# Attention on one Trainium2 core: the first layer's scores as three products of high and low parts, split by GpSimd three steps ahead, and the local layers' corner blocks merged over two heads

## The diff under test

In the first layer the queries and keys are each split into a high part (fp32r) and the rest, and the scores are made by `split_mm` from them. ACT writes the keys' high part (two halves as before) and a full fp32 copy `k_s`, and the queries' full copy `q_s`; GpSimd makes the low part of the keys (two subtractions of 64x256), and of each query pair a high copy and a subtraction of 128x256. Scores are made three steps ahead with four buffers, so PE, ACT and DVE follow the order that the local rounds already have, the projections move to other steps, and the sinks are set once a group.

In the local rounds the key buffer gets 32 more columns per pair, a copy of keys 96 to 127 of the second head behind its own keys, one more ACT copy per half sequence. The second head's exponentials are laid ahead of the first's, so the two corners (32 keys each) lie side by side; for t = 1 one transpose and one product of 130 columns with `v_c` serve both. `v_c` holds the last 32 value rows of tile 0 of both heads, in a block pattern with zeros around it, put there by SP with two DMAs from `v_l` for each half sequence. The copy out of PSUM for t = 1 takes 288 contiguous columns, not 2x160. SP's waits and loads are put in another order around these DMAs.

```diff
-        k_c = turns[:, 1536:1536 + 4 * S].rearrange("p (o e s) -> p o e s", o=2, e=2)
-        q_c = turns[:, 1536 + 4 * S:1536 + 6 * S].rearrange("p (o s) -> p o s", o=2)
+        k_s = turns[:, 1536:1536 + S]
+        q_s = turns[:, 1536 + S:1536 + 3 * S].rearrange("p (o s) -> p o s", o=2)
+        q_hi, q_lo, k_0, k_1, k_2 = (qk_arena[:, n * 2 * S:(n + 1) * 2 * S].rearrange("p (o s) -> p o s", o=2) for n in range(5))
+        k_hi, k_lo = (k_0, xt_both[:, 1, :, 0:S]), (k_1, k_2)
...
-        A = Att("w_", GH, 2, 2)
-        B = Att("l_", LH, 3, 4)
+        A = Att("w_", GH, 3, 4, (2 * P, 4 * P))
+        B = Att("l_", LH, 3, 4, (2 * P, 2 * (P + LOCAL)), True)
...
-        A_SIDE = ((0, 3, 0), (2, 4, 0), (3, 0, 1), (4, 1, 1), (6, 2, 1))
-        A_TURN = ((0, 3, 0), (2, 4, 0), (4, 0, 1), (5, 1, 1), (6, 2, 1))
-        AX_AT, AV_AT = 3, (5, 7)
-        AZ_AT, AS_AT, AN_AT = 3, 4, 6
+        A_SIDE = ((0, 4, 0), (1, 0, 1), (3, 1, 1), (5, 2, 1), (7, 3, 1))
+        A_TURN = ((0, 4, 0), (3, 0, 1), (4, 1, 1), (5, 2, 1), (7, 3, 1))
+        AX_AT, AV_AT = 1, (5, 7)
+        AZ_AT, AS_AT, AN_AT = 3, 4, 7
...
-        A_SPANS, B_SPANS = ((0, P), (0, S)), ((0, P), (P - LOCAL, P + LOCAL))
+        A_SPANS, B_SPANS = ((P, 2 * P), (S, 2 * S)), ((P, 2 * P), (P + LOCAL, 2 * P + LOCAL))
...
+            def place_corners(z, it):
+
+                sp.wait_ge(lp_act.sem, lp_act.after(it * 2 + z, 5))
+                settle(sp)
+                for e in range(2):
+                    sp.dma_start(v_c[(2 - e) * LOCAL:(3 - e) * LOCAL, 4 * z:4 * z + 4, e * VW:(e + 1) * VW],
+                                 v_l[P - LOCAL:P, 0, HC * z:HC * z + HC, :].rearrange("p (q e) d -> p q e d", e=2)[:, :, e, :],
+                                 ).then_inc(v_moved[z].sem, 16)
...
             def double(l, c, place):
                 it = batch_number(l, c, 0)
                 fi, slot = chunk_of(l, c, place)
+                place_corners(1, it)
+                if place == "start":
+                    reload_wo(l, 1, it - 1)
                 if place != "first":
                     load_shifted(slot, fi, l_res.after(it, 0))
...
+                place_corners(0, it + 1)
+                place_corners(1, it + 1)
+                if place == "last":
+                    return
+                place_corners(0, it + 2)
+                if place == "end":
+                    reload_wo(l + 1, 0, it + 1)
...
+            def split_keys(it, odd):
+
+                pool.wait_ge(proj_done.sem, proj_done.after(it, 1))
+                pool.wait_ge(A.scores.sem, A.scores.after(it, -GH))
+                settle(pool)
+                nc.gpsimd.tensor_tensor(k_lo[odd][0:HD, 0, :], k_s[0:HD, :], k_hi[odd][0:HD, 0, :].bitcast(F32),
+                                        ALU.subtract).then_inc(k_half.sem, 1)
+                pool.wait_ge(k_half.sem, k_half.after(it, 1))
+                settle(pool)
+                nc.gpsimd.tensor_tensor(k_lo[odd][HD:P, 1, :], k_s[HD:P, :], k_hi[odd][HD:P, 1, :].bitcast(F32),
+                                        ALU.subtract).then_inc(qk_split.sem, 1)
...
+            def split_queries(it, p):
+
+                pool.wait_ge(proj_done.sem, proj_done.after(it, p + 2))
+                pool.wait_ge(A.scores.sem, A.scores.after(it, 2 * p - 2))
+                settle(pool)
+                nc.gpsimd.tensor_copy(q_hi[:, p % 2, :], q_s[:, p % 2, :]).then_inc(q_hi_done.sem, 1)
+                pool.wait_ge(q_hi_done.sem, q_hi_done.after(it, p + 1))
+                settle(pool)
+                nc.gpsimd.tensor_tensor(q_lo[:, p % 2, :], q_s[:, p % 2, :], q_hi[:, p % 2, :].bitcast(F32),
+                                        ALU.subtract).then_inc(qk_split.sem, 1)
+
+            def group(it, sinks, next_sinks, odd, then, rstd, rows):
+                split_queries(it, 3)
+                sinks_pool(pool, it, range(1, 2), sinks)
+                if then:
+                    split_keys(it + 1, 1 - odd)
+                sinks_pool(pool, it, range(2, 3), sinks)
+                if then:
+                    split_queries(it + 1, 0)
+                sinks_pool(pool, it, range(3, GP), sinks)
+                if then:
+                    split_queries(it + 1, 1)
+                rstd()
+                if then:
+                    sinks_pool(pool, it + 1, range(1), next_sinks)
+                    split_queries(it + 1, 2)
+                rows()
...
                         r = slice(HD * e, HD * e + HD)
-                        last = nc.scalar.activation(k_c[r, odd, e, :], bank[b][r, 0:S], ACT.Identity,
-                                                    bias=bk_c[r, bass.ds(g, 1)])
+                        nc.scalar.activation(k_hi[odd][r, e, :], bank[b][r, 0:S], ACT.Identity, bias=bk_c[r, bass.ds(g, 1)])
+                    last = nc.scalar.activation(k_s, bank[b][:, 0:S], ACT.Identity, bias=bk_c[:, bass.ds(g, 1)])
...
+                    if c % 2 == 0:
+                        last = nc.scalar.activation(kt_l[r, 4 * z:4 * z + 4, 2 * S:2 * S + LOCAL], turned[r, :, P - LOCAL:P],
+                                                    ACT.Copy)
...
-                        return nc.tensor.matmul(bank[B_S[t]][:, 0:2 * w].rearrange("p (e n) -> p e n", e=2),
-                                                q_c[:, p % 2, t * P:(t + 1) * P], k_c[:, (odd + ahead) % 2, :, 0:w],
-                                                start=True, stop=True)
+                        return split_mm(bank[B_S[t]][:, 0:2 * w].rearrange("p (e n) -> p e n", e=2),
+                                        (q_hi[:, p % 2, ts], q_lo[:, p % 2, ts]),
+                                        (k_hi[o][:, :, 0:w], k_lo[o][:, :, 0:w]))
...
             def tr(h):
...
                 for e in range(2):
-                    for k in range(t + 1):
-                        o, c = (e * (t + 1) + k) * P, (e * (t + 1) + t - k) * P
-                        last = nc.tensor.transpose(bank[B_T[t]][:, o:o + P], p_e[:, h % B.ring, c:c + P], ident[:, :])
+                    c = 0 if e == 1 else 2 * w - P
+                    last = nc.tensor.transpose(bank[B_T[t]][:, e * P:(e + 1) * P], probs[:, c:c + P], ident[:, :])
+                if t == 1:
+                    last = nc.tensor.transpose(bank[B_T[t]][:, 2 * P:3 * P], probs[:, P - LOCAL:2 * P - LOCAL], ident[:, :])
                 return last
...
+                if t == 1:
+                    if p % (LP // 2) == 0:
+                        moved = v_moved[p // (LP // 2)]
+                        pe.wait_ge(moved.sem, moved.after(it, 32))
+                    nc.tensor.matmul(bank[B_O][:, 2 * VW:4 * VW], p_t[:, t, 2 * P:3 * P], v_c[:, p, :], start=True, stop=False,
+                                     skip_group_check=True)
                 for e in range(2):
-                    for k in range(t + 1):
-                        c = (e * (t + 1) + k) * P
-                        last = nc.tensor.matmul(o_ps(e, t), p_t[:, t, c:c + P], v_l[:, t - k, 2 * p + e, :],
-                                                start=(k == 0), stop=(k == t))
+                    last = nc.tensor.matmul(o_ps(e, t), p_t[:, t, e * P:(e + 1) * P], v_l[:, t, 2 * p + e, :],
+                                            start=(t == 0), stop=True, skip_group_check=True)
```

More of the change, by code:

```diff
@@ L626, in double @@
                     load_w1(l + 1)
-                    for half in range(2):
-                        sp.wait_ge(B.y.sem, B.y.after(it + 1, (half + 1) * LP // 2))
-                        settle(sp)
-                        load_wo(l + 1, half)
+                if place in ("first", "start"):
+                    reload_qkv(l)
+                place_corners(0, it + 1)
[5 more added lines that the diff above has]
+                    reload_wo(l + 1, 0, it + 1)
                 if place == "start":
-                    reload_qkv(l)
                     sp.wait_ge(f_res.sem, f_res.after(fi, 2))
@@ L1003, in side @@
                             split_w1(l)
-                    att_act(act, B, it, span(B, first, last), B_SPANS, start, side, False,
-                            lambda i: fi is not None and i + e * LH in F_RELIEF)
+                    att_act(act, B, it, span(B, first, last), B_SPANS, start, side, False, none)
             shift_x(0, 0, False)
@@ L1620, in wo_of @@
                         return wo_l[:, p % LP, :]
-                    att_pe(pe, B, it, span(B, first, last), before, side, scores, tr, pv, wo_of)
+                    att_pe(pe, B, it, span(B, first, last), before, side, scores, tr, lambda h: pv(h, it), wo_of)
             for z in range(2):
```

173 lines of the change are left out of this document (99 added, 74 removed).

## The program it belongs to

```python
# first layer: 64 heads of 64, 8 key and value heads, window 128, sinks
scores = einsum('bhqd,bhkd->bhqk', q, k) / 8, masked to q >= k and q - k < 128
probs = softmax(concat([scores, sink]))[..., :-1]
x = layernorm(x + (probs @ v) @ Wo.T + bo)
# six rounds: 16 heads of 64, each query sees at most 32 keys back
q, k = rotary(l2norm(x_shifted @ Wq)), rotary(l2norm(x_shifted @ Wk))
x = softmax(8 * q @ k.T, masked to 0 <= i - j <= 32) @ v @ Wo + x
x = (a * gelu(gate)) @ W2 + b2 + x
x = layernorm(x_first + x)
```

## Baseline

| | |
|---|---|
| median of three runs | 3639.32 us (3637.88 to 3642.22) |
| the profiled execution | 3642.16 us, span 3640.2 us |
| PE, share of the span busy | 93% |
| ACT | 74% |
| DVE | 68% |
| POOL | 49% |
| mean granted TensorE clock | 0.985 |

### One profiled run, no edit

How to read it: one execution, slowest core, us unless ns; L and a number is a source line. 1 busy time by engine, 2 the same in 40 slices (tenths; PEclk the granted TensorE clock), 3 DMA queues, 4 the chain that set the end, 5 groups by cost and what they waited for, 6 DMA issues and landing times.

```text
span 3640.2 us, 93225 instructions
## 1 busy us (share of the span) xinstructions
PE 3385.2 (93%) x23496; PEld 2876.3 (79%) x23496; DVE 2477.2 (68%) x8983; ACT 2708.4 (74%) x6677; POOL 1786.8 (49%) x2082
## 2 busy tenths in 40 slices
PE   7999999999999699998999999999999999999996
PEld 6888888888888488877887878887887778887885
DVE  4666666566665577777777767776778767777775
ACT  5676766766766588887878878877788877887874
POOL 0000000000000577777677767776777777777672
PEclk9999999999999699999999999999999999999998
DMA  3001000010101000000000000000000000000000
GB/s 106 36 37 40 37 38 37 37 38 37 40 37 57 19 5 5 3 11 26 4 4 8 28 8 4 8 28 7 3 3 11 25 8 4 8 28 7 4 4 15
DMA packets 62375, 78.95 MB, mean 22 GB/s; under 512 B 30070, under 2 KB 41972, under 8 KB 60916
## 3 DMA queue, kind: packets, MB, share of 16 engines
q1 hardware_dynamic: 61940, 74.13, 5.9%
HBM read 24.85 MB, written 1.05 MB: 7 GB/s over the span
## 4 chain that ended last, share of the span: by engine, by line
PE 63%; issue 10%; POOL 9%; ACT 8%; DVE 7%; ACTq 1%; DMA 1%; DVEq 0%; POOLq 0%; SPq 0%
PE bank L1442 9%; PE bank L1415 9%; PE bank L1516 7%; PE bank L447 6%; PE bank L1499 5%; PE bank L1422 5%; PE bank L1326 4%; PE bank L1328 4%; PE bank L1327 4%; POOL r_s L770 3%; PE bank L1507 3%; PE bank L1491 3%; PE bank L439 3%; POOL rinv L772 2%; PE bank L1536 2%
## 5 line engine op out<-in xcount | busy, mean ns | idle before, releaser
L506 ACT ACTIVATE p_e<-s_m,row_min 128x128 f32<-128x128 f32 (+2 forms) x2560 | 954.3, 425 | 7.3 <-DVE row_min L463 2.9
L463 DVE CUSTOM_DVE_ANT_0 s_m<-bank,mask_l,q_neg 128x128 f32<-128x128 f32 (+1 forms) x1536 | 498.2, 361 | 376.3 <-PE bank L1499 352.3
L522 ACT ACTIVATE p_t<-bank 128x256 f32<-128x256 f32 (+2 forms) x1024 | 462.7, 452 | 353.4 <-PE bank L1422 244.5
L1516 PEld LDWEIGHTS bank<-v_both,p_t 128*128 128x128 f32 x4608 | 597.3, 192 | 119.2 <-ACT p_t L522 77.4
L772 POOL TENSOR_TENSOR rinv<-sfl,neg_half 128x8 f32<-128x8 f32 x384 | 682.8, 1778 | 0.0
L1516 PE MATMUL bank<-v_both,p_t 128*128 128x65 f32 x4608 | 613.6, 269 | 49.9 <-ACT p_t L522 38.6
L463 DVE CUSTOM_DVE_ANT_0 s_m<-bank,mask_w,sink_g 128x128 f32<-128x128 f32 (+1 forms) x1024 | 387.6, 415 | 398.0 <-PE bank L1415 396.7
L545 POOL TENSOR_TENSOR row_sink<-row_min,rows_b 128x4 f32<-128x4 f32 x256 | 50.9, 199 | 1075.0 <-DVE row_min L463 1075.0
L770 POOL TENSOR_TENSOR r_s<-turns 128x512 f32<-128x512 f32 x384 | 518.5, 1350 | 30.7
L1499 PE MATMUL bank<-f_arena 128*128 128x256 f32 (+1 forms) x1536 | 510.2, 414 | 14.1 <-issue 13.5
L1415 PE MATMUL bank<-turns 128*128 128x256 f32 (+1 forms) x1024 | 414.2, 486 | 0.2 <-issue 0.2
(11 more groups left out here) (153 smaller groups left out, 6943.2 us busy)
## 6 DMA issues: line engine op xcount, KB each, us to landing
w_stage<-wr_arena SPq DMA_DIRECT2D x40, 384.0 KB, 2.6
raw<-in_wqkv SPq DMA_DIRECT2D x7, 1536.0 KB, 6.1
w_stage<-wr_arena SPq DMA_DIRECT2D x40, 256.0 KB, 2.3
w_stage<-wg_arena SPq DMA_DIRECT2D x24, 384.0 KB, 2.6
w_stage<-wg_arena SPq DMA_DIRECT2D x24, 256.0 KB, 2.3
wo_l<-in_wo_l SPq DMA_DIRECT2D x12, 256.0 KB, 3.1
f_in<-x_cur SPq DMA_DIRECT2D x24, 128.0 KB
f_in<-x_cur SPq DMA_DIRECT2D x24, 127.0 KB
```

The lines of the kernel that those rows point to most:

```text
L463: nc.vector.tensor_tensor_reduce(out=s_m[:, h % a.ring, e * w:(e + 1) * w], in0=bank[B_S[t]][:, e * w:(e + 1) * w], in1=mask, scale=scale( ...
L506: last = nc.scalar.activation(p_e[:, h % a.ring, o:o + w], s_m[:, h % a.ring, e * w:(e + 1) * w], ACT.Exp, bias=row_min[:, c:c + 1], scale ...
L522: nc.scalar.activation(p_t[:, t, 0:2 * (pad + w)].rearrange("p (e n) -> p e n", e=2)[:, :, 0:w], bank[B_T[t]][:, 0:2 * (pad + w)].rearrang ...
L1516: last = nc.tensor.matmul(o_ps(e, t), p_t[:, t, c:c + P], v_l[:, t - k, 2 * p + e, :], start=(k == 0), stop=(k == t))
```

## Expected

PE was taken as the bound: 97% of the first layer's chain, 47.2% of the local rounds'. 3642.2 - 58 (first layer) - 53 (local rounds) = 3531; the profiled execution being 2.8 us above the median, 3528 us, range 3455 to 3595.

## Timing with the edit

Faster: a run takes 1.8% less time than it did.

The changed kernel takes **3575.85 us** (median of four runs, 3570.88 to 3578.32), the kernel before 3639.44 in the same comparison: a ratio of 0.982, 95% interval 0.9804 to 0.9835. It is faster by 64 us. The forecast was 3528, so 48 us of the expected gain did not come, and the time lies closest to the rival in which nothing of PE's saving shows in the local rounds (3584).

A forecast was written before the change was run, and what follows sets the result against it.

The forecast's parts named there:

- the rival in which nothing of PE's saving shows in the local rounds: Local rounds: POOL's and ACT's chains take PE's place, so none of the saving shows; 3584 us, chance 0.19.
- First layer, the products: First-layer scores: three products cost 1.05 us a pair instead of 1.30, sparing 64 us over 256 pairs.
- the rival in which the first product really costs more: First-layer scores: the first product costs 0.08 and 0.2 us more, so that layer gains nothing; 3592 us, chance 0.05.
- the quarter price: First-layer scores: a product costs a quarter of the fp32 one, gaining 83 us instead of 64; 3509 us, chance 0.07.
- POOL's prices: First layer: copy 0.40 us, subtraction 0.78, at most 6.3 us a group beside PE's group of about 16.6.
- The delay of 2.4 us: First layer: a query pair's low part takes 2.4 us, within 4.4 us of PE work between its projection and scores.
- the slower rival: First layer: POOL's delay sets the pace if copy and subtraction take about 1.9 us each; 3708 us, chance 0.05.
- The turns: First layer, seven changes of sequence: keys and first queries come late, some 0.4 us each, 3 us in all.
- Local rounds, the work spared: Local rounds: fewer transposes and value products spare PE 0.31 us a pair, 119 us over 384 pairs.
- 119 x 0.47 = 56 us: Local rounds: of PE's 119 us spared, the share of PE's lines in the chain, 47.2%, shows: 56 us.
- Additions in the local rounds: Local rounds: corner key copies add 27 us of ACT, a shorter copy saves 11; 3 us shows, SP's DMAs nothing.
- The feed-forward's input: Local rounds: DVE's 22.2 us wait for this input grows by 15 us, counted as nothing since POOL's norm chain sets that stretch.

The follow-up runs named there:

- no_corner: The kernel before without the two corner transposes and two corner value products at t = 1, nothing added: 3600.97 us, ratio 0.9888.
- rot_after: The changed kernel with DVE's second rotation product cut from 512 columns to 64: 3493.33 us, ratio 0.9588.
- rot_before: The kernel before with DVE's second rotation product cut from 512 columns to 64: 3599.29 us, ratio 0.9878.
- no_kcopy: The changed kernel without ACT's copy of the corner keys: 3576.24 us, ratio 0.9817.
- the spread kernel: The changed kernel with rotation projections at steps 2, 4, 5, 7 and 10, 12, 13, 15 instead of 2 to 5 and 10 to 13: 3597.91 us.

## Afterwards

### Why the prediction was right, and where it was wrong

**First layer, the products: right in size.** Three products follow each other as forecast. PE's timeline of a steady group:

```profile
508.37 0.28 PE L1416 MATMUL bank<-xt_both,qk_arena 128*128 128x256 f32 x1
508.49 0.28 PE L1417 MATMUL bank<-xt_both,qk_arena 128*128 128x256 f32 x1
508.61 0.28 PE L1418 MATMUL bank<-qk_arena 128*128 128x256 f32 x1
508.73 0.60 PE L1512 MATMUL bank<-ident,p_e 128*128 128x128 f32 x4
...
509.70 0.48 PE L1416 MATMUL bank<-xt_both,qk_arena 128*128 128x512 f32 x1
510.01 0.40 PE L1417 MATMUL bank<-xt_both,qk_arena 128*128 128x512 f32 x1
510.25 0.39 PE L1418 MATMUL bank<-qk_arena 128*128 128x512 f32 x1
510.48 1.00 PE L1532 MATMUL bank<-v_both,p_t 128*128 x8
```

0.12 each for 256 columns, 0.235 for 512, where 0.125 and 0.225 were taken. The product behind a transpose reads 0.31 (509.70 to 510.01), and the group got shorter all the same, by the full 1.0 us (17.76 to about 16.75): the long first product was the tail of the work ahead of it, as argued, and the rival in which the first product really costs more is out. So is the quarter price, and for it the trace is enough: 120 and 235 ns, where a quarter of the fp32 products is 110 and 215. The Trainium skill, TensorE: Matmul & The Clock Gate, section on 56 ns against 53.3 ns, gives about 109 and 216 ns by N / 2.4 GHz plus 2.5 ns; the trace does not agree with that for these products, each of which has its own weight load.

**POOL's prices: right.** The groups by shape:

```profile
L775 POOL TENSOR_TENSOR qk_arena<-turns,qk_arena 128x256 fp32r<-128x256 f32 x256 | 189.0, 738 | 46.6 <-POOL qk_arena L772 45.9 <-DVE row_min L478 0.7
L772 POOL CAST qk_arena<-turns 128x256 fp32r<-128x256 f32 x256 | 102.2, 399 | 256.6 <-ACT turns L980 254.3 <-PE bank L1418 1.0 <-POOL qk_arena L762 0.3
```

399 ns for the copy (0.40 was its lower bound) and 738 for the subtraction (0.78). The delay of 2.4 us fits the lead of 4.4 (two slips of the prediction, 9.2 us for the slowed prices where the terms give 9.9, and 4.85 where they give 4.83, changed nothing), and the slower rival with its 1.9 us an operation has nothing under it.

**The turns: mis-sized.** By the timelines, from transposes to transposes, four of the seven groups with a turn gained 0.45 to 0.6 us (19.21 to 18.74, say) where a steady one gained 1.0, one gained nothing, and two that were long already lost: 21.23 to 22.29 and 21.47 to 23.09. Together the seven are 0.7 us longer and not 7 shorter: 7.7 us given up against the 3 counted. In the two long ones the clock fell: PE stood 2.36 and 2.50 us with nothing to be seen that it waited for, and from 450.1 to 453.5 us and from 726.6 to 730.0 us the granted clock was 0.50, which costs at most 1.7 us each (an estimate: half of the stretch). Before, PE stood 1.96 and 2.20 us at these places and the clock stayed at 1.00 in the whole first layer. The seven groups behind a turn gained up to 0.5 less than a steady one, one of them (behind the first fall) 1.1 less, in all 2.9 us that the forecast had not, and the very first group 1.2. The start cost 3 us as forecast (the first transposes at 39.87 us, 36.9 before). 64 - 7.7 - 2.9 - 1.2 - 3 = 49, against 51 measured at the last record and a forecast of 58: 7 us of the miss.

**Local rounds, the work spared: right.** A pair is shorter on PE by 0.44 + 0.84 - 0.33 - 0.62 = 0.33 us (0.31 forecast). Its busy time fell by 89 us of the 119. Up to 13 us of the rest are the clock, as records at 1.2 GHz are longer; that what then remains stays in "busy" fits with the 85 more waits in the list (254 to 339), each followed by a record that nothing overlaps, but was only argued.

**Local rounds, how much of it shows: wrong, and the step that failed.** "119 x 0.47 = 56 us" took PE's share of the chain as the share of a saving that shows. It was 17.5 us, 15%: 36 of the 48 missing us (on 53 forecast). What took the other 39 of the 56: most went into longer waits of PE, and up to 13 us into the lower clock that came with them, a term that the prediction did not have. A chain is drawn for the kernel as it stands. It names who ended each wait, and says nothing of how close the second was. In a kernel whose four engines are busy at 93, 80, 73 and 71%, PE meets the others again every few steps. That its lead over them was mostly smaller than what it was spared is read from the step lengths: 3.6 us a double shorter in one set of steps, 2.9 longer in the other. `no_corner` shows the same share (16%) for twice the work, and `rot_after` a share of 44% (52.6 / 119) once DVE is relieved. Even there the share of the chain says too much: PE's listed lines hold 74% of it in `rot_before` (1300 to 3400 us, summed as the 47.2% were). The prediction had the opposite case as a rival, but named "POOL's and ACT's chains" for it; the runs name DVE first.

The remaining 5 of the 48 lie between the two parts (0.9) and in how the profiled executions stand to the medians.

**Additions in the local rounds: 3 us forecast, nothing found.** The corner keys' copy took 260 ns (0.28 estimated), the shorter copy from PSUM 405 (0.03 less than the earlier trace rows), and `no_kcopy` made no difference.

**The feed-forward's input: a side remark that missed.** It was said that its wait grows by 15 us and costs nothing. It did not grow, against the earlier trace rows:

```profile
L1120 DVE BATCH_NORM_STATS2 stats<-f_in 128x6 f32<-128x128 f32 x96 | 21.0, 281 | 23.0 <-DMA f_in<-x_cur 22.9
```

22.9 us for 22.2, as the steps ahead of it did not get shorter as a whole.

**The signs of the section on the changed profile:** three products, no wait for POOL's low parts but one of 0.4 us, and a group shorter by 1.0 us came; PE's share in the local rounds fell further than "about 91%", to 90% in the stretch from 1250 to 3450 us and 89% to the end of the span.

### What to carry to other kernels

The share of the chain that an engine holds was no estimate here for how much of a saving on it shows (47% against 15%, and 74% against 44% with DVE relieved), and here it was only an upper end. What to do instead: list, step by step, how long the next engine would still have kept the first one waiting, and count only the steps in which it has room. A cheap probe for that is to leave out twice the work on the same engine (`no_corner`: 16%) or some of the next engine's (`rot_after`: the saving tripled), before the real change is written. Compare the granted clock of both kernels as well: the longer waits of PE here went with 27 us more at 1.2 GHz, at most 13 us of time. And look through the in-order streams of the helpers for work that is not urgent ahead of work that is: moving GpSimd's sum was worth 39 us on the spread kernel.

### What the runs showed of the hardware

A DVE product of 128x512 with both inputs in SBUF takes 0.68 us when GpSimd is idle and 1.63 when it starts during GpSimd's 128x512 sum. GpSimd's timeline beside DVE's row at 2028.18 above:

```profile
2027.99 1.26 POOL L860 TENSOR_TENSOR r_s<-turns 128x512 f32<-128x512 f32 x1
...
2032.69 1.81 POOL L860 TENSOR_TENSOR r_s<-turns 128x512 f32<-128x512 f32 x1
```

GpSimd began at 2027.99 and held until 2029.25; DVE began at 2028.18 and ended at 2029.81, 0.56 after that. The other way round, DVE's product began at 2032.68 (0.68 us) and GpSimd's at 2032.69, and it took 1.81 us instead of 1.26. In both cases the second ends about as late as if it had waited for the end of the first. That agrees with the Trainium skill, SBUF — State Buffer, section "Who interferes with whom": a DVE instruction with two SBUF inputs contends with a GpSimd instruction that reads SBUF, and the one that issues first blocks the other. In the spread order the collisions only moved: DVE's first product fell to a mean of 709 ns (824), and the second rose to 1026 (795).
